# DLRM dot interaction and top layers on 8 cores: a limit on gathers in flight, constants in four pieces, wider products, a shared part

### What does this kernel compute?

```python
e = jnp.stack([tbl_0[ids[:, 0]], ..., tbl_31[ids[:, 31]]], axis=1)   # (2048, 32, 256)
iu, ju = jnp.triu_indices(32, k=1)
z = jnp.einsum('bnd,bmd->bnm', e, e)[:, iu, ju]                      # 496 dot products a sample
h = jnp.concatenate([z, dense_ctx], axis=1)                          # 512 features
h = jnp.maximum(h @ W_top1 + b_top1, 0.0)                            # 512 x 512
h = jnp.maximum(h @ W_top2 + b_top2, 0.0)                            # 512 x 256
y = h @ W_top3                                                       # 256 x 1
```

### Which lines change?

GpSimd waits before it gathers unit u until unit u - 2 has been transposed. The constants become one array that is loaded in four pieces of 32 partitions, sent behind units 0, 2, 4 and 6; the row numbers and the identity come in one first transfer. The products of a group become 128 wide, except in the last batch, which keeps 64. The first two batches go through the layers together as one part of 128 samples, with their first bias added by ScalarE.

```diff
+PARTS = ((0, 1), (2,), (3,), (4,))
+AHEAD = 2
+LOAD_BEHIND = (0, 2, 4, 6)
...
         def _(sp):
-            sp.dma_start(places_sb[:, :], places).then_inc(places_loaded, 16)
-            sp.dma_start(ident[:, :], eye).then_inc(eye_loaded, 16)
-            sp.dma_start(cap_dense[:, :], dense).then_inc(dense_loaded, 16)
-            sp.dma_start(small_sb[:, :], small).then_inc(small_loaded, 16)
-
-            sp.wait_ge(gathered[1], 16 * UNIT)
-            sp.dma_start(w1_sb[:, :, :], w1).then_inc(w1_loaded, 16)
-            sp.dma_start(w2_sb[:, :, :], w2).then_inc(w2_loaded, 16)
-            sp.wait_ge(y_ready, nbatch)
+            sp.dma_start(early_sb[:, :], early).then_inc(early_loaded, 16)
+            for i, u in enumerate(LOAD_BEHIND):
+
+                part = slice(i * P // len(LOAD_BEHIND), (i + 1) * P // len(LOAD_BEHIND))
+                sp.wait_ge(gathered[u], 16 * units[u][1])
+                sp.dma_start(consts_sb[part, :], consts[part, :]).then_inc(consts_loaded, 16)
+            sp.wait_ge(y_ready, npart)
...
             for u, (first, n) in enumerate(units):
+                if u >= AHEAD:
+
+                    pool.wait_ge(transposed, u - AHEAD + 1)
                 for g in range(first, first + n):
                     pool.indirect_dma_start(
...
+                    step = PAIR if batch_of[g] == last else P
                     for c in range(NCHUNK):
-                        for q in range(0, P, PAIR):
-                            x = rows_t[:, g % RING, c, q:q + PAIR]
+                        for q in range(0, P, step):
+                            x = rows_t[:, g % RING, c, q:q + step]
                             at = (g - start) * P + q
-                            done = nc.tensor.matmul(gp[r % 2][q:q + PAIR, at:at + PAIR], x, x,
+                            done = nc.tensor.matmul(gp[r % 2][q:q + step, at:at + step], x, x,
                                                     start=(c == 0), stop=(c == NCHUNK - 1))
...
                     if at == 0:
 
-                        pe.wait_ge(small_loaded, 16)
-                        pe.wait_ge(w1_loaded, 16)
-                        pe.wait_ge(w2_loaded, 16)
+                        pe.wait_ge(consts_loaded, 16 * len(LOAD_BEHIND))
```

More of the change, by code:

```diff
@@ L46 @@
 RING = 16
[L49 to L52, removed]
+AHEAD = 2
+LOAD_BEHIND = (0, 2, 4, 6)
+NHID = (4, 512, 256)
+BATCH_BEFORE_DOTS = {"pick": 2}
+BATCH_AFTER_DOTS = {"turn": 0, "features": 4}
+LATE_BATCH_BEFORE_DOTS = {"pick": 2, "features": 7}
+LATE_BATCH_AFTER_DOTS = {"turn": 0}
+PART_BEFORE_DOTS = {"score": 12}
+PART_AFTER_DOTS = {"layer1a": 4, "layer1b": 6, "flip": 8, "layer2": 10, "layer3": 14}
+TILED_BEFORE_DOTS = {"score": 10}
+TILED_AFTER_DOTS = {"layer1a": 4, "layer1b": 4, "flip": 6, "layer2": 8, "layer3": 12}
 def pair_rows():
@@ L72, in batches, with part_ranges @@
     return [(sum(SIZES[:b]), n) for b, n in enumerate(SIZES)]
-def small_sizes():
-    return sorted({n * NSLOT for n in SIZES})
+def part_ranges():
+    starts = [first for first, n in batches()]
+    return [(starts[p[0]], sum(SIZES[b] for b in p)) for p in PARTS]
 def plan(ngroup):
@@ L86, in plan, with stages_at @@
     ends = [first + n for first, n in batches()]
-    last = len(ends) - 1
-    def stages_at(unit, follow, follow_late):
+    part_ends = [first + n for first, n in part_ranges()]
+    last, last_part = len(ends) - 1, len(part_ends) - 1
+    def stages_at(unit, of_batch, of_late_batch, of_part, of_tiled_part):
         first, n = unit
-        return [(stage, b) for b in range(last) for stage, after in (follow if b < last - 1 else follow_late).items()
-                if first < ends[b] + after <= first + n]
+        at = [(stage, b) for b in range(last)
+              for stage, after in (of_batch if b < last - 1 else of_late_batch).items()
+              if first < ends[b] + after <= first + n]
+        at += [(stage, p) for p in range(last_part - 1)
+               for stage, after in (of_part if len(PARTS[p]) > 1 else of_tiled_part).items()
+               if first < part_ends[p] + after <= first + n]
+        return at
     stages = []
@@ L98, in plan, with dlrm_tower @@
         stages.append(("rows", u))
-        stages += stages_at(unit, BEFORE_DOTS, LATE_BEFORE_DOTS)
+        stages += stages_at(unit, BATCH_BEFORE_DOTS, LATE_BATCH_BEFORE_DOTS, PART_BEFORE_DOTS,
+                            TILED_BEFORE_DOTS)
         stages += [("dots", w) for w in (u - 1, u) if w >= 0 and (sum(units[w]) in ends) == (w == u)]
-        stages += stages_at(unit, AFTER_DOTS, LATE_AFTER_DOTS)
-    stages.append(("finish", last))
+        stages += stages_at(unit, BATCH_AFTER_DOTS, LATE_BATCH_AFTER_DOTS, PART_AFTER_DOTS,
+                            TILED_AFTER_DOTS)
+    stages.append(("finish", last_part))
     return units, rounds, stages
-def dlrm_tower(nc, places, table, dense, w1, w2, small, eye, out):
+def dlrm_tower(nc, early, table, consts, out):
     fp32 = mybir.dt.float32
@@ L111, in dlrm_tower @@
     ACT = mybir.ActivationFunctionType
-    ngroup = places.shape[1] - 1
+    ngroup = early.shape[1] - P - 1
     units, rounds, stages = plan(ngroup)
@@ L117, in dlrm_tower @@
     last = nbatch - 1
-    K1, nhid1 = w1.shape[1:]
+    K1, nhid1, nhid2 = NHID
     M1 = nhid1 // P
-    nhid2 = w2.shape[2]
     NHALF = K1 // NCLASS
     assert NHALF == 2 and NROW == NDENSE
-    samples = [n * NSLOT for first, n in batch]
-    tiles = [P // s for s in samples]
+    part = part_ranges()
+    npart = len(part)
+    last_part = npart - 1
+    part_of = {b: p for p, of in enumerate(PARTS) for b in of}
+    samples = [n * NSLOT for first, n in part]
+    tiles = [P // n for n in samples]
     outs1 = [nhid1 // t for t in tiles]
     outs2 = [nhid2 // t for t in tiles]
+    assert all(n * t == P for n, t in zip(samples, tiles))
     NXP = 2
@@ L143, in sem @@
             return ctx.enter_context(nc.semaphore(name))
-        places_sb = sb("places_sb", [P, ngroup + 1], int32)
+        early_sb = sb("early_sb", [P, ngroup + 1 + P], int32)
+        places_sb = early_sb[:, 0:ngroup + 1]
+        ident = early_sb[:, ngroup + 1:].bitcast(fp32)
         row_of = sb("row_of", [P, ngroup], int32)
@@ L152, in dlrm_tower @@
         feat = sb("feat", [P, nbatch, NROW * RUN])
[L154 to L162, removed]
-        y_row = sb("y_row", [1, ngroup * NSLOT])
[L165 to L173, removed]
+        consts_sb = sb("consts_sb", list(consts.shape))
+        ncap = 1 + nbatch * NROW
+        small_sizes = sorted({n for n in samples if n < P})
+        widths = [ncap, M1, nhid2, nhid2, K1 * nhid1, M1 * nhid2]
+        for n in small_sizes:
+            widths += [nhid1 * n // P, nhid2 * n // P, nhid2 * n // P, n]
+        starts = [sum(widths[:i]) for i in range(len(widths) + 1)]
+        fields = [consts_sb[:, left:right] for left, right in zip(starts, starts[1:])]
+        cap_dense, bias1_t, bias2, weight3, w1_flat, w2_flat = fields[0:6]
+        small_parts = {n: fields[6 + 4 * i:10 + 4 * i] for i, n in enumerate(small_sizes)}
+        w1_sb = w1_flat.rearrange("p (k n) -> p k n", n=nhid1)
+        w2_sb = w2_flat.rearrange("p (k n) -> p k n", n=nhid2)
+        feat_t = sb("feat_t", [P, K1, ngroup * NSLOT])
+        sum1 = [sb(f"sum1_{p}", [P, outs1[p]]) for p in range(npart)]
+        hid1 = [sb(f"hid1_{p}", [P, outs1[p]]) for p in range(npart)]
+        weighed = [sb(f"weighed{p}", [P, outs2[p]]) for p in range(npart)]
+        part_score = sb("part_score", [P, npart])
+        y_row = sb("y_row", [1, ngroup * NSLOT])
         xp = [pb(f"xp{i}", [P, UNIT, NCHUNK, P]) for i in range(NXP)]
@@ L177, in dlrm_tower @@
         mlp = [pb(f"mlp{i}", [P, nhid1]) for i in range(4)]
[L179 to L184, removed]
+        early_loaded = sem("early_loaded")
+        consts_loaded = sem("consts_loaded")
         row_of_ready = sem("row_of_ready")
@@ L211, in features_psum, with layer1_psum, flip_psum, layer2_psum @@
             return (xp[0][:, 0, 0, :], mlp[3][:, 0:P])[h] if b == last else mlp[1 + 2 * h][:, 0:P]
[L213 to L223, removed]
+        def layer1_psum(p):
+            return gp[0][:, 0:outs1[p]] if p == last_part else mlp[0][:, 0:outs1[p]]
+        def flip_psum(p):
+            return xp[0][:, 0, 0, 0:outs1[p]] if p == last_part else mlp[1][:, 0:outs1[p]]
+        def layer2_psum(p):
+            return xp[1][:, 0, 0, 0:outs2[p]] if p == last_part else mlp[2][:, 0:outs2[p]]
+        def layer3_psum(p):
+            return gp[1][0:1, 0:samples[p]] if p == last_part else mlp[3][0:1, 0:samples[p]]
+        def sample_range(first, n):
+            return slice(first * NSLOT, (first + n) * NSLOT)
         def rows_t_taken(engine, u):
@@ L247, in rounds_upto, with y_place @@
             return sum(batch_of[first] <= b for first, n in rounds)
-        def y_place(b):
-            first, n = batch[b]
-            return y_row[0:1, first * NSLOT:(first + n) * NSLOT]
+        def y_place(p):
```

(172 more changed lines are left out.)

### What did one profiled run look like?

One profiled execution on the slowest core, in us unless ns is written; L12 is line 12 of the kernel. 1 busy time (PEld: TensorE's weight loads), 2 busy tenths in 40 slices (PEclk: granted clock), 3 DMA queues, 4 the chain that ended last, 5 costly groups with the idle time before them and its releaser, 6 DMA issues.

```text
span 156.1 us, 2173 instructions; the slowest of 8 cores (92.4 to 156.1 us)
## 1 busy us (share of the span) xinstructions
PE 64.3 (41%) x920; PEld 48.3 (31%) x920; DVE 33.2 (21%) x98; ACT 24.8 (16%) x72; POOL 60.8 (39%) x68
## 2 busy tenths in 40 slices
PE   0070520000200100000000006988997999798974
PEld 0050410000100000000000004765875687567762
DVE  1010000000000000000001011274457344747461
ACT  3010000001000000000001002241454233433531
POOL 2777777777777777777750000000000000000000
PEclk9999999999999999999999999999999999999999
DMA  3859963333433343333430000000000000000000
GB/s 34 207 125 231 307 169 119 101 101 113 112 112 101 101 113 114 108 101 103 112 117 4 0 0 0 4 0 4 0 4 2 0 4 2 4 0 0 4 4 0
DMA packets 3948, 10.69 MB, mean 68 GB/s; under 512 B 1377, under 2 KB 1506, under 8 KB 3810
## 3 DMA queue, kind: packets, MB, share of 16 engines
q0 software_dynamic: 3072, 8.39, 19.2%
q1 hardware_dynamic: 866, 2.16, 5.5%
HBM read 10.54 MB, written 0.00 MB: 68 GB/s over the span
## 4 chain that ended last, share of the span: by engine, by line
another core or an unknown queue 51%; PE 27%; DVE 12%; issue 7%; DMA 1%; ACT 0%; DVEq 0%
PE gp L308 10%; PE xp L289 7%; DVE rows_t L481 4%; PE mlp L328 4%; DVE square L497 3%; DVE dots L488 3%; PE mlp L358 2%; DMA places_sb<-places 1%; PE mlp L340 1%; DVE feat L509 1%; PE gp L328 1%; PE mlp L347 0%; DVE feat_t L519 0%; PE mlp L368 0%
## 5 line engine op out<-in xcount | busy, mean ns | idle before, releaser
L274 POOL DMA_INDIRECT rows<-table,row_of x64 | 60.6, 948 | 19.6 <-issue 17.0
L308 PE MATMUL gp<-rows_t 128*64 128x64 f32 x512 | 26.7, 245 | 61.2 <-DVE rows_t L481 31.0
L308 PEld LDWEIGHTS gp<-rows_t 128*64 128x64 f32 x512 | 20.8, 152 | 68.9 <-issue 33.6
L289 PE MATMUL xp<-ident,rows 128*128 128x128 f32 x128 | 24.0, 316 | 25.3 <-issue 16.5
L488 DVE COPY dots<-gp 32x128 f32<-32x128 f32 (+2 forms) x34 | 9.7, 285 | 91.0 <-remote 73.0
L289 PEld LDWEIGHTS xp<-ident,rows 128*128 128x128 f32 x128 | 15.9, 158 | 29.6 <-issue 27.6
L424 ACT COPY rows_t<-xp 128x512 f32<-128x512 f32 (+1 forms) x17 | 9.7, 573 | 67.6 <-remote 39.3
L431 ACT COPY dots<-gp 32x128 f32<-32x128 f32 (+2 forms) x34 | 8.5, 249 | 53.3 <-remote 46.0
L481 DVE COPY rows_t<-xp 128x512 f32<-128x512 f32 (+1 forms) x16 | 10.8, 675 | 16.6 <-issue 7.7
L328 PE MATMUL mlp<-w_sb,feat_t 128*64 128x256 f32 (+1 forms) x80 | 6.9, 341 | 1.6 <-DVE feat_t L519 1.6
L497 DVE STREAM_TRANSPOSE square<-dots 128x256 f32<-128x256 f32 x10 | 5.6, 603 | 0.5
(11 more groups left out here) (33 smaller groups left out, 15.3 us busy)
## 6 DMA issues: line engine op xcount, KB each, us to landing
rows<-table,row_of POOLq DMA_INDIRECT x64
w_sb<-w SPq DMA_DIRECT2D x1, 1024.0 KB
w_sb<-w SPq DMA_DIRECT2D x1, 512.0 KB
small_sb<-small SPq DMA_DIRECT2D x1, 432.0 KB, 4.4
ident<-eye SPq DMA_DIRECT2D x1, 64.0 KB, 3.4
cap_dense<-dense SPq DMA_DIRECT2D x1, 40.5 KB, 3.4
places_sb<-places SPq DMA_DIRECT2D x1, 32.5 KB, 1.8
y<-y_row SPq DMA_DIRECT2D x1, 1.0 KB
```

Of the source, the lines that this page charges most:

```text
L274: pool.indirect_dma_start(out=rows[:, g, :], out_offset=None, in_=table[:, :], in_offset=bass.IndirectOffsetOnAxis(ap=row_of[:, g:g + 1].b ...
L289: done = nc.tensor.transpose(xp[u % NXP][:, h, c, :], rows[:, first + h, c * P:(c + 1) * P], ident[:, :])
L308: done = nc.tensor.matmul(gp[r % 2][q:q + PAIR, at:at + PAIR], x, x, start=(c == 0), stop=(c == NCHUNK - 1))
```

### How long did it take before?

| | |
|---|---|
| median of 3 runs | 157.16 us (156.7 to 158.28) |
| the profiled execution, slowest core (core 3) | 156.1 us span, 2173 instructions |
| spans of the 8 cores | 92.4 to 156.1 us |
| PE busy, the slowest core | 64.3 us (41%), 920 matmuls |
| DVE, ACT busy | 33.2 us (21%), 24.8 us (16%) |
| gathers (L274), x64 | 60.6 us busy, 948 ns each, plus 17.0 us "issue" before them |
| transposes of rows (L289), x128 | 24.0 us, 316 ns each |
| products (L308), x512 | 26.7 us; 61.2 us of idle time before them |
| chain that ended last | another core or an unknown queue 51%; PE 27%; DVE 12% |

### What was predicted before the run?

The prediction took die 0, standing still while gathers stream, to bound the kernel. With the limit, die 1's 94 us plus 9 for the limit's price gave 103, plus 4 for starvation left on die 0: 107 us, range 97 to 130.

### Did it help?

New time over old: 0.7788, so faster.

The changed kernel takes 123.24 us (median of 5 runs, 122.14 to 124.87) where the kernel before takes 157.64 us (median of 5, 156.7 to 158.28): a ratio of 0.7788 if only the runs in the faster of the chip's two states are counted, with a 95% interval of 0.7713 to 0.7863, and 0.782 by the two medians. The two dies differ in all these runs, so their spans are given apart.

The account below looks back on a forecast made before the run.

Parts of the forecast that it names:

- Where the time came from: Die 0, 153.6 us against 94.1: TensorE stands still while gathers stream; the limit stops the stream, bringing die 0 close to die 1.
- Starved of instructions: On die 0, all engines but GpSimd look short of instructions while gathers stream; about 60 us of work runs after them.
- The strongest rival: Starvation lasts while any gather is in flight: 33 x 3 + 60 = 160 us or more; chance of slower by over 1%: 0.06.
- the price of the limit: GpSimd held two units ahead of TensorE: 0.2 us a unit, 6 over 33 units, plus 3 around the layers; 9 us.
- The standstills left on die 0: Starvation remaining on die 0 under the limit, added as 4 us.
- Wider products ... are worth little: Wider products, fewer instructions and constants in pieces shorten TensorE, not the limit beside gathers; worth little, no size given.

Follow-up runs that it names:

- run 91: Not a follow-up run: part of "had run 91 matmuls", the matmuls TensorE had executed on core 3 of the kernel before at the first q8 packet, 98 us.

### Why was the prediction right in the way and too low in the time?

The prediction was 107 us, from 157, with a range of 97 to 130; the kernel takes 123.24.

**Where the time came from was right.** The prediction had it that the kernel before was bound by die 0, where the other engines stand still as long as gathers stream, and that a limit tied to TensorE's progress would break this, because a TensorE that falls behind stops the stream. That is the main cause of the measured outcome: with GpSimd's wait alone added the kernel before went from 158.28 to 132.13 us, and with the wait alone taken out the changed kernel took 158.1, die 0 at 152.3 and die 1 at 93.1.

**What the limit does was named only in part.** It is more than a cap of two units on the gathers in flight: with GpSimd held by the rows' own landings instead, the kernel before took 158.25 us, and that cap held GpSimd only four times. What counts is how closely the gathers follow each other. With the gathers set 1.76 us apart by idle work on GpSimd, and no limit at all, all eight cores ended between 127.5 and 128.7 us, where with gathers 1.22 us apart one die takes some 60 us longer than the other. The limit thins the stream: in the changed kernel the gathers start 1.59 to 1.65 us apart on average on die 0, but also 1.48 to 1.53 on die 1, which did not need it. The average does not decide alone: with GpSimd's wait alone added, the gathers of core 3 were 1.81 us apart on average, in runs of up to four at 1.22, and VectorE still waited 18.7 us for late signals. Wider spacing also means fewer gathers in flight, and no run separates these two.

**"Starved of instructions" was not borne out, and what holds the engines up instead is known only in part.** The prediction read the standstill as a lack of instructions on all engines but GpSimd. On core 3 of the kernel before ScalarE and VectorE, idle for 46 and 73 us, took up their copies at the same instant, 66 us after the products they needed; on core 1 they did the same at 71.33 us, amid the gathers and 53 us after theirs. One late signal of TensorE, for which both wait, gives that at once; two engines that each lack instructions would have to get them at the same instant by chance or by a common cause. That is an argument, and no run separates the two. The transfers of instructions (queues q8 and q14) fit it. The DMA queues of core 3 before, from 20 to 92 us and from 92 us to the end:

```profile
q0 software_dynamic: 2516, 6.85, 33.1%
q14 instruction: 1, 0.01, 0.0%
...
q8 instruction: 7, 0.11, 0.7%
q14 instruction: 2, 0.02, 0.1%
```

The q8 packets came only after the standstill, the first at 98 us, when TensorE had run 91 matmuls; on core 5 of the other die, which did not stand still, the first came between 24 and 26 us, with 86 matmuls done by 25 us. So they came at about the same point of the program on both, and do not look like what the engines stood waiting for. The Trainium skill, in "Runtime: NRT & Kernel Launch" under "Instruction fetch mechanics", says that an engine's instructions are refilled in blocks of 16 KiB; the trace agrees, with 0.11 MB in 7 packets.

A late signal does not explain all of it either. From 41 to 63 us TensorE of that core itself ran single matmuls, 2.9 us apart, of which the trace shows no wait for anything; they are gone in the changed kernel, and why they were slow no run shows.

**The strongest rival** was that die 0 stays stalled as long as any gather is in flight, for 160 us or more. It did not happen: the changed kernel took 123.24 us, and the kernel with gathers 1.76 us apart had them under way all the time without a standstill.

**The term that was mis-sized is the price of the limit.** The prediction put 9 us on it: 94 us on die 1 were to become 103, by 0.2 us for each of the 33 units and 3 us for stretches in which TensorE is in the layers. Die 1 took 112.9, which is 19 us more than before. With four units instead of two die 1 took 93.1 us and the whole kernel 115.89, so all of die 1's loss is the limit of two; on core 7 (die 1) GpSimd waited 23.5 us for transposes in 25 waits, and 1.9 us with four units.

The price is not spread over the units as the prediction had it. In mid-run the limit costs next to nothing; the chain of core 7 of the changed kernel:

```profile
42.11 0.94 POOL rows L294
...
43.32 2.74 DMA rows<-table,row_of
46.06 0.04 issue
46.11 0.67 PE xp L309 x4
46.77 0.26 issue
47.03 0.94 POOL rows L294
```

That is a loop of 4.92 us for two units, as long as their four gathers take anyway. What GpSimd stood idle before gathers beyond the 0.27 us that lie between any two comes, on the four cores of die 1, to 9 to 11 us before 36 us, where the constants come in and a landing took up to 6.6 us (core 5) after its issue instead of the 3.63 at most that the prediction allowed; to 0.7 to 1.6 us from 36 to 60 us; and to 7 to 8 us after that, most of it around the stretches in which TensorE is in the layers. The transposes were not the error: the prediction took 1.28 us for four, and on this chain they took 0.67, or 1.13 early on.

The standstills left on die 0 were put at 4 us, and the slowest core, at 120.9 us in the profiled run, is 8 above die 1's median. The sum also left out what lies between a span and the time: 120.9 and 122.69 us for that same run. With 10 us too few for the price, 4 for the standstills and 2 here, the 16 us between the forecast and the 123.24 are accounted for to within a microsecond. All three erred the same way, and the measured time lies in the range because the range reached far upwards.

**"Wider products ... are worth little" was wrong.** The prediction reasoned that TensorE is not the limit beside gathers. Under a short limit it is part of the loop: GpSimd waits for its transposes. With 64-wide products the changed kernel took 128.56 us instead of 123.24. The products of a unit cost more 128 wide at the full clock (0.89 us against 0.69), but with them the granted clock averaged 0.95 instead of 0.82 on die 1, and on core 3 a transpose took 334 ns instead of 375. That the clock is the way by which the time was gained fits these numbers; no run holds it fixed.

**What stays open.** By which path the gathers hold up TensorE's signals and its own matmuls, and why on one die only (die 0 in most of these runs, die 1 on the chip on which the gathers were set apart by idle work), no run shows. For an unbroken stream the bound on the pace lies between 1.22 and 1.76 us; it was not narrowed. The 3.6 us of the constants in pieces, the shared part and the rest were not told apart.

### What carries over to other kernels?

When one die is far slower than the other with the same program, look for waits whose release the trace can't find and for engines that start at the same instant long after their input was ready; then ask which stream was running meanwhile. A limit tied to the consumer is a brake that can be made to act on the troubled cores alone, but its length is a price for all the others if it is too short (here two units cost die 1 19.8 us and four cost it nothing). Size it by the longest landing and by the stretches in which the consumer is busy with something else, not by a loop in mid-run, where even the short limit cost next to nothing. An engine that is not the bottleneck becomes part of the path as soon as another waits for it.

### What did the runs show of the hardware?

- In an unbroken stream of gathers of 128 rows by GpSimd, one every 1.22 us, the four cores of one die stood still: on core 3 copies by ScalarE and VectorE began 66 and 71 us after the TensorE work that they needed, and TensorE ran single matmuls 2.9 us apart. The other die ended some 60 us earlier. The slow die was die 0 in the profile of the kernel before (153.6 against 94.1 us) and die 1 on another chip (150.5 to 155.4 against 92.4 to 97.3 us). That it was not the overlap with the weights showed when the weights landed first: 167.13 us.
- At a gather every 1.76 us no core stood still (127.5 to 128.7 us). With gathers in runs of up to four at 1.22 us and pauses between, 1.81 us apart on average on core 3, short delays were left: 18.7 us of VectorE's waits.
- With wider products, and nothing else changed, the granted clock was higher: 0.89 and 0.95 on the two dies against 0.83 and 0.82 with 64-wide ones, at 39.4 us of products on core 3 against 30.3.
- In the kernels paced by GpSimd all cores ran at a granted clock near 0.79 (1.76 us between gathers) or 0.73 (2.19 us), and it cost little that shows: GpSimd makes up 71% and 79% of the chains that ended last.
